# Key and value projections interleaved in two 64-row tiles of TensorE

## The chip, the cores and the metric

The program runs on one core of one Trainium2 chip. The metric is device time in microseconds (us) of one execution. Engines are named as the profile names them: PE is TensorE's matmuls, PEld its weight loads, DVE VectorE, ACT ScalarE, POOL GpSimd, SP the engine that issues most DMAs.

## The reference, cut to what matters

A perceiver block on 128 query rows of width 256: cross attention over 12544 context rows (16 heads of 16 columns), then a small causal attention without softmax, then a top-1 mixture of experts. The change lies in the cross attention:

```python
q = x_norm @ Wq.T; k = ctx @ Wk.T; v = ctx @ Wv.T          # ctx: 12544 x 256
dot = q_h @ k_h.T / 4                                      # per head, 128 x 12544
out = softmax(dot, axis=-1) @ v_h                          # per head, 128 x 16
x = x + out @ Wo.T + bo
```

## The kernel before, in words

The context is streamed in 49 chunks of 256 rows. Nine chunks at the head and eight at the tail are written out; the 32 between run in a loop whose body holds four chunks and runs eight times (`chunks`). Each engine has its own program, in the order written; semaphores are the only link.

Products are done in halves: `ctx_hi`, `wk_hi`, `wv_hi` are fp16 roundings, `ctx_lo`, `wk_lo`, `wv_lo` the fp16 rests, and a projection is hi·hi + hi·lo + lo·hi. For chunk c, PE's program has in order:

- four tiles of scores (`pe_scores`, L484), i = 0, 1 first. One tile is 8 matmuls of 128 columns, in pairs: one on rows 0 to 63 of the array, one on rows 64 to 127, into two PSUM banks of `s_ps`. Tile i needs the exponentials of tile i-2 done, since `s_ps` holds two tiles;
- keys of chunk c+2 into bank `k_ps` (`pe_keys`, L447): two groups of six matmuls on all 128 rows, 256 columns each;
- values of chunk c+1 into bank `v_ps` (`pe_values`, L463): the same size, two groups of six;
- scores i = 2, 3;
- weighted sums (`pe_weighted`, L499): tiles 2, 3 of chunk c-1 and 0, 1 of chunk c, 64 matmuls in all, each on a column strip of the array, accumulated in `o_ps`.

ACT makes the exponentials `weights_f` of a scores tile (L677), `ctx_hi` of chunk c+3 (L653) and `k_hi` (L659), both after the second exponential. DVE makes `k_lo` from `k_ps` and `k_hi` (L726), then `v_st` from `v_ps` (L735), then in some chunks splits expert weights (L831, L834). POOL makes `ctx_lo` (L406). SP stacks `k_hi` and `k_lo` into `kst` by DMA and loads context and expert weights. `kst` of chunk c+2 is first read two chunks later.

In the names of the rows below a number after a buffer is dropped, so `ctx_hi` stands for four buffers, `k_hi` for two.

Of the kernel before, what the change touches and what calls it, by code (L numbers as in the profile page):

```python
# [30 lines left out]
P = 128  # L31
T = 128
D = 256
KT = D // P
# [7 lines left out]
AHEAD = 2  # L42
# [10 lines left out]
TILE = P // 2  # L53
# [51 lines left out]
def perceiver_kernel(nc, x, ctx_t, wq, wk, wv, wo, bo, w1, b1c, b1v, w2, b2, wg, m1, m2, consts, out):  # L105
    with ExitStack() as ctx:
# [56 lines left out]
        ctx_hi = [ssb(f"ctx_hi{i}", [P, KT, CH], FP16) for i in range(RING)]  # L163
        ctx_lo = [ssb(f"ctx_lo{i}", [P, KT, CH], FP16) for i in range(RING)]
        k_hi = [ssb(f"k_hi{i}", [P, KT, CH], FP16) for i in range(KBUF)]
        k_lo = [ssb(f"k_lo{i}", [P, KT, CH], FP16) for i in range(KBUF)]
# [11 lines left out]
        wk_hi = ssb("wk_hi", [P, KT, D], FP16)  # L178
        wk_lo = ssb("wk_lo", [P, KT, D], FP16)
        wv_hi = ssb("wv_hi", [P, KT, D], FP16)  # L180
        wv_lo = ssb("wv_lo", [P, KT, D], FP16)
# [52 lines left out]
        k_ps3 = k_ps[:, :].rearrange("p (m k) -> p m k", m=KT)  # L234
        v_ps3 = v_ps[:, :].rearrange("p (t d) -> p t d", t=KEYT)
# [201 lines left out]
        def pe_keys(pe, s, c, k, m):  # L437

            b = c.ring(k)
            if m == 0:  # L440
                pe.wait_ge(s("ctx_lo"), c.n(k + 1))
                if c.has(k - 1):
                    pe.wait_ge(s("k_lo"), c.n(k))
            n = 0
            for w, src in ((wk_hi, ctx_hi), (wk_hi, ctx_lo), (wk_lo, ctx_hi)):
                for e in range(KT):
                    mm = nc.tensor.matmul(k_ps3[:, m, :], w[:, e, m * P:(m + 1) * P], src[b][:, e, :],  # L447
                                          start=(n == 0), stop=(n == 5))
                    n += 1
            if m == KT - 1:  # L450
                mm.then_inc(s("keys"), 1)

        def pe_values(pe, s, c, k, t):
# [12 lines left out]
            if t == KEYT - 1:  # L466
                mm.then_inc(s("values"), 1)

        def pe_scores(pe, s, c, i):

            t, half = i // 2, i % 2
            b = c.ring(0)
            key0 = t * P
            if i == 0:
                pe.wait_ge(s(f"stack{c.parity(0)}"), 16 * NDMA * c.fills(0))
            if not c.has(-1) and i < 2:
                pe.wait_ge(s(("q_st_a", "q_st_b")[i]), 1)
            if c.has(0 if i >= 2 else -1):
                pe.wait_ge(s("weights"), Q4 * c.n(0) + (i - 1))
            for j in range(NPAIR // 2):  # L480
                p = half * (NPAIR // 2) + j
                for a in range(2):
                    rows = slice(TILE * a, TILE * a + TILE)
                    mm = nc.tensor.matmul(s_ps[half][:, a * 512 + j * T:a * 512 + (j + 1) * T],  # L484
                                          kst[b][rows, p, key0:key0 + P], q_st[rows, p, :], start=True, stop=True)
            mm.then_inc(s("scores"), 1)
# [102 lines left out]
        def pe_pass(pe, s, first):  # L589


            pe_clear([0, 1] * (WARM if first else 1))
            c = Chunk(0)
            if first:
                pe.wait_ge(pro("cleared"), CLEARED)
                pe_first_keys(pe)
                pe.wait_ge(pro("q_first"), 1)
                pe_turn_queries(pe, pro, q_first, q_tp_first)
                pe_warm(2)
                pe_keys(pe, s, c, 1, 0)  # L600
                pe.wait_ge(pro("q_st_a"), 1)
                pe.wait_ge(pro("q_st_b"), 1)
                pe.wait_ge(pro("kst_first"), 16)
                pe_first_max(pe)
                pe_keys(pe, s, c, 1, 1)
                pe.wait_ge(pro("wv_lo"), 1)
                pe_values(pe, s, c, 0, 0)
                pe.wait_ge(pro("q_rep"), 2)
            else:
                for k in range(2):  # L610
                    for m in range(KT):
                        pe_keys(pe, s, c, k, m)
                pe_values(pe, s, c, 0, 0)
            pe.wait_ge(s("row_max"), 1)
            pe_turn_queries(pe, s)
            if first:
                pe_clear([0, 1])
            pe_values(pe, s, c, 0, 1)

            def body(c):  # L620
                final = c.it is None and c.u == NCH - 1
                if not final:
                    for i in (0, 1):
                        pe_scores(pe, s, c, i)
                if c.has(AHEAD):
                    for m in range(KT):
                        pe_keys(pe, s, c, AHEAD, m)
                if c.has(1):
                    for t in range(KEYT):
                        pe_values(pe, s, c, 1, t)  # L630
                if not final:
                    for i in (2, 3):
                        pe_scores(pe, s, c, i)
                if c.has(-1):
                    for i in (2, 3):
                        pe_weighted(pe, s, Chunk(c.u - 1, c.it), i)
                if final:
                    for i in (2, 3):
                        pe_scores(pe, s, c, i)
                for i in (0, 1):  # L640
                    if c.it is None and c.u == NCH - 2:
                        pe_scores(pe, s, Chunk(NCH - 1), i)
                    pe_weighted(pe, s, c, i)
            chunks(pe, body)
            for i in (2, 3):
                pe_weighted(pe, s, Chunk(NCH - 1), i)
# [32 lines left out]
        def act_pass(act, s, first):  # L679
            c = Chunk(0)  # L680
# [33 lines left out]
            def body(c):  # L714
                for i in range(Q4):
                    act_weights(act, s, c, i)
                    if i == 1 and c.has(AHEAD + 1):
                        act_ctx_hi(act, s, c, AHEAD + 1)
                    if i == 1 and c.has(AHEAD):
                        act_keys(act, s, c, AHEAD)  # L720
            chunks(act, body)

# [7 lines left out]
        def dve_values(dve, s, c, k):  # L730
            b = c.ring(k)
            dve.wait_ge(s("values"), c.n(k + 1))
            if c.has(k - RING):
                dve.wait_ge(s("weighted"), Q4 * c.n(k - RING + 1))
            nc.vector.tensor_scalar(v_st[b][:, :, :, 0:HD], v_ps3.rearrange("p t (h d) -> p t h d", h=H),  # L735
                                    1.0 / GROWN, None, ALU.mult)\
              .then_inc(s("v_ready"), 1)
# [44 lines left out]
        def dve_pass(dve, s, first):  # L782
            c = Chunk(0)
# [31 lines left out]
            dve_values(dve, s, c, 0)  # L815

            def body(c):
                if c.has(AHEAD):
                    dve_keys(dve, s, c, AHEAD)
                if c.has(1):  # L820
                    dve_values(dve, s, c, 1)
                if first and c.it is None and 3 <= c.u < HEAD:
                    dve_centring(dve, c.u - 3)
                if first:
                    dve_experts(dve, c)
# [658 lines left out]
```

## Time and profile before

| what | value |
|---|---|
| median of three runs | 332.36 us (331.58, 332.36, 335.02) |
| profiled execution, its own time | 331.24 us |
| span of the profiled execution | 329.4 us |
| PE busy | 318.8 us, 97% of the span |
| ACT busy | 251.8 us, 76% |
| DVE busy | 146.5 us, 44% |
| share of PE in the chain that ended last | 91% |

The span runs from the first instruction to the last of the profiled execution; the rest of its own time lies around that. A busy PE is one with a matmul in flight, which is not the same as one that streams columns all the time: matmuls overlap, and the time from one start to the next tells more than the duration of one.

### The profile page before, as it was taken

Reading aid. Unit: us, or ns where it says so; the run is one execution under the profiler, and the core shown is the slowest. Engines: PE = TensorE matmul, PEld = TensorE weight load, DVE = VectorE, ACT = ScalarE, POOL = GpSimd, SP = SyncE. Lnnn points to the kernel's source line nnn. Section 1 sums busy time; section 2 is a strip of 40 time slices with the busy share of each in tenths; the row PEclk is TensorE's granted clock in tenths of the full one; section 3 lists DMA queues with packets and bytes.
Section 4 is the critical chain, followed back from the end, with each engine's and each line's share of the span. In section 5 each row is a group of like instructions: output and inputs, shape, how many; then the busy total and the mean of one; then the engine's idle time right before and its main releaser. Section 6 shows DMA issues by size and latency. Waiting matters only on the chain.

```text
span 329.4 us, 14778 instructions
## 1 busy us (share of the span) xinstructions
PE 318.8 (97%) x6281; PEld 259.1 (79%) x6284; DVE 146.5 (44%) x292; ACT 251.8 (76%) x321; POOL 66.0 (20%) x73
## 2 busy tenths in 40 slices
PE   8899999999999999999999999999999999989894
PEld 3678888888888888888888888888888888757462
DVE  7531484835535334445254262344442444434671
ACT  5688888888888888888888888888888888841130
POOL 7421212212121211212121211212121211002000
PEclk9999999999999999999999999999999999999999
DMA  6567745537454373373454543633723744109300
GB/s 184 160 191 234 240 170 175 199 103 255 142 210 138 100 257 109 112 254 99 149 202 140 192 160 110 241 125 96 270 82 130 238 134 174 50 2 356 158 2 23
DMA packets 35702, 52.43 MB, mean 159 GB/s; under 512 B 6740, under 2 KB 26964, under 8 KB 33620
## 3 DMA queue, kind: packets, MB, share of 16 engines
q1 hardware_dynamic: 35380, 51.76, 47.3%
q8 instruction: 24, 0.39, 0.5%
q10 hardware_dynamic: 288, 0.20, 0.2%
q14 instruction: 10, 0.08, 0.1%
HBM read 32.52 MB, written 0.13 MB: 99 GB/s over the span
## 4 chain that ended last, share of the span: by engine, by line
PE 91%; DVE 5%; ACT 1%; issue 1%; DVEq 0%; ACTq 0%
PE o_ps L499 27%; PE k_ps L447 21%; PE v_ps L463 19%; PE s_ps L484 16%; ACT weights_f L677 1%; PE v_ps L1401 1%; PE s_ps L1368 1%; DVE kst L787 1%; PE k_ps L1389 1%; DVE attn L1146 0%; PE s_ps L1316 0%; DVE hid_sum L1216 0%; PE o_ps L1284 0%; PE s_ps L1431 0%; PE s_ps L1284 0%
## 5 line engine op out<-in xcount | busy, mean ns | idle before, releaser
L677 ACT ACTIVATE weights_f<-s_ps 128x1024 f32<-128x1024 f32 x196 | 189.9, 1021 | 40.5 <-PE s_ps L484 39.9
L406 POOL TENSOR_TENSOR ctx_lo<-ctx_f,ctx_hi 128x512 f16<-128x512 f32 x49 | 56.7, 1156 | 209.6 <-ACT ctx_hi L653 208.0
L499 PE MATMUL o_ps<-weights_f,v_st 128*17 128x128 f32 x3136 | 95.7, 273 | 0.2 <-ACT weights_f L677 0.2
L726 DVE SCALAR_TENSOR_TENSOR k_lo<-k_ps,k_hi 128x512 f16<-128x512 f32 x49 | 33.8, 691 | 136.3 <-ACT k_hi L659 136.3
L499 PEld LDWEIGHTS o_ps<-weights_f,v_st 128*17 128x17 f32 x3136 | 81.1, 97 | 5.8 <-ACT weights_f L677 0.5
L484 PE MATMUL s_ps<-q_st,kst 64*128 64x128 f16 x1568 | 61.5, 217 | 0.5 <-ACT weights_f L677 0.4
L484 PEld LDWEIGHTS s_ps<-q_st,kst 64*128 64x128 f16 x1568 | 44.0, 94 | 21.9 <-issue 17.5
L447 PE MATMUL k_ps<-ctx_hi,wk_hi 128*128 128x256 f16 x192 | 37.1, 275 | 0.7 <-DVE k_lo L726 0.7
L463 PE MATMUL v_ps<-wv_hi,ctx_hi 128*128 128x256 f16 x196 | 37.4, 273 | 0.0
L463 PE MATMUL v_ps<-wv_lo,ctx_hi 128*128 128x256 f16 x196 | 37.4, 273 | 0.0
L463 PE MATMUL v_ps<-wv_hi,ctx_lo 128*128 128x256 f16 x196 | 37.4, 273 | 0.0
L447 PE MATMUL k_ps<-ctx_lo,wk_hi 128*128 128x256 f16 x192 | 36.6, 273 | 0.0
L447 PE MATMUL k_ps<-ctx_hi,wk_lo 128*128 128x256 f16 x192 | 36.6, 273 | 0.0
L735 DVE TENSOR_SCALAR v_st<-v_ps 128x512 f32<-128x512 f32 x49 | 33.4, 681 | 1.9 <-PE v_ps L463 1.9
L834 DVE SCALAR_TENSOR_TENSOR m_lo<-stage,m_hi 128x512 f32 (+1 forms) x48 | 32.6, 706 | 3.3
L653 ACT ACTIVATE ctx_hi<-ctx_f 128x512 f16<-128x512 f32 x49 | 30.9, 631 | 0.1
L659 ACT ACTIVATE k_hi<-k_ps 128x512 f16<-128x512 f32 x49 | 29.3, 599 | 1.4 <-PE k_ps L447 1.3
L831 DVE TENSOR_SCALAR m_hi<-stage 128x512 f32 (+1 forms) x48 | 18.8, 421 | 11.1 <-DMA stage<-in_m 11.0
L463 PEld LDWEIGHTS v_ps<-wv_hi,ctx_hi 128*128 128x128 f16 x196 | 19.1, 98 | 2.5
L463 PEld LDWEIGHTS v_ps<-wv_hi,ctx_lo 128*128 128x128 f16 x196 | 19.2, 98 | 2.2
L463 PEld LDWEIGHTS v_ps<-wv_lo,ctx_hi 128*128 128x128 f16 x196 | 19.2, 98 | 2.2
L447 PEld LDWEIGHTS k_ps<-ctx_lo,wk_hi 128*128 128x128 f16 x192 | 18.8, 98 | 2.2
(202 smaller groups left out, 166.2 us busy)
## 6 DMA issues: line engine op xcount, KB each, us to landing
ctx_f<-in_ctx_t SPq DMA_DIRECT2D x49, 256.0 KB, 2.8
kst<-k_hi SPq DMA_DIRECT2D x98, 128.0 KB, 2.1
stage<-in_m SPq DMA_DIRECT2D x12, 1024.0 KB, 5.0
kst<-k_lo SPq DMA_DIRECT2D x49, 128.0 KB, 2.1
m_sb<-in_m SPq DMA_DIRECT2D x4, 1024.0 KB, 8.5
w_sb<-in_w SPq DMA_DIRECT2D x1, 768.0 KB
stage<-in_wk SPq DMA_DIRECT2D x1, 256.0 KB, 3.0
wq_sb<-in_wq SPq DMA_DIRECT2D x2, 128.0 KB, 4.2
```

The costliest lines, as they stand in the source:

```text
L406: nc.gpsimd.tensor_tensor(ctx_lo[b][:, :, :], ctx_f[c.parity(k)][:, :, :], ctx_hi[b][:, :, :], ALU.subtract).then_inc(s("ctx_lo"), 1)
L447: mm = nc.tensor.matmul(k_ps3[:, m, :], w[:, e, m * P:(m + 1) * P], src[b][:, e, :], start=(n == 0), stop=(n == 5))
L463: mm = nc.tensor.matmul(v_ps3[:, t, :], src[b][:, e, t * P:(t + 1) * P], w[:, e, :], start=(n == 0), stop=(n == 5))
L484: mm = nc.tensor.matmul(s_ps[half][:, a * 512 + j * T:a * 512 + (j + 1) * T], kst[b][rows, p, key0:key0 + P], q_st[rows, p, :], start=True ...
L499: mm = nc.tensor.matmul(o_ps[half][PR * j:PR * j + VC, col:col + T], v_st[b][:, t, half * HH + h, :], weights_of(c, i)[:, w:w + T], start= ...
L653: nc.scalar.activation(ctx_hi[b][:, :, :], ctx_f[c.parity(k)][:, :, :], ACT.Copy).then_inc(s("ctx_hi"), 1)
L659: nc.scalar.activation(k_hi[c.parity(k)][:, :, :], k_ps3, ACT.Copy, scale=1.0 / GROWN)\
L677: nc.scalar.activation(weights_of(c, i)[:, :], s_ps[i % 2][:, :], ACT.Exp).then_inc(s("weights"), 1)
L726: nc.vector.scalar_tensor_tensor(out=k_lo[b][:, :, :], in0=k_ps3, scalar=1.0 / GROWN, in1=k_hi[b][:, :, :], op0=ALU.mult, op1=ALU.subtract ...
L735: nc.vector.tensor_scalar(v_st[b][:, :, :, 0:HD], v_ps3.rearrange("p t (h d) -> p t h d", h=H), 1.0 / GROWN, None, ALU.mult)\
L831: nc.vector.tensor_scalar(hi[:, a, :], stage[:, a, :], GROWN, None, ALU.mult).then_inc(pro("expert_hi"), 1)
L834: op = nc.vector.scalar_tensor_tensor(out=lo[:, a, :], in0=stage[:, a, :], scalar=GROWN, in1=hi[:, a, :], op0=ALU.mult, op1=ALU.subtract)
```

## The change

In every chunk that has a chunk c+2, the two projections become one function that is called twice, with a tile of scores behind each call. A matmul of 128 rows is cut into two of 64 rows. The first call (`part` 0) does keys on rows 0 to 63 and values on rows 64 to 127, one after the other in the program; the second call does keys on rows 64 to 127 and values on rows 0 to 63, and adds to what the first left in the banks. Keys and values write different banks. The second call waits for the semaphore `upper` that the last matmul of the first call raises. Both `keys` and `values` are raised at the end of the second call. ACT makes `k_hi` after the third exponential, not the second. DVE makes `v_st` before `k_lo`. The first two chunks' projections, made ahead of the loop, and the last chunk's values stay on 128 rows.

```diff
--- before.py
+++ after.py
@@ -466,6 +466,41 @@
             if t == KEYT - 1:
                 mm.then_inc(s("values"), 1)
 
+        def pe_projections(pe, s, c, part):
+
+            bk, bv = c.ring(AHEAD), c.ring(1)
+
+            def keys(m, n, a):
+                w, src = ((wk_hi, ctx_hi), (wk_lo, ctx_hi), (wk_hi, ctx_lo))[n // KT]
+                rows = slice(TILE * a, TILE * a + TILE)
+                return nc.tensor.matmul(k_ps3[:, m, :], w[rows, n % KT, m * P:(m + 1) * P], src[bk][rows, n % KT, :],
+                                        start=(part == 0 and m == 0 and n == 0), stop=(part == 1 and n == 3 * KT - 1),
+                                        skip_group_check=True)
+
+            def values(t, n, a):
+                src, w = ((ctx_hi, wv_hi), (ctx_hi, wv_lo), (ctx_lo, wv_hi))[n // KT]
+                rows = slice(TILE * a, TILE * a + TILE)
+                return nc.tensor.matmul(v_ps3[:, t, :], src[bv][rows, n % KT, t * P:(t + 1) * P], w[rows, n % KT, :],
+                                        start=(part == 0 and t == 0 and n == 0), stop=(part == 1 and n == 3 * KT - 1),
+                                        skip_group_check=True)
+
+            if part == 0:
+                pe.wait_ge(s("ctx_lo"), c.n(AHEAD + 1))
+                if c.has(AHEAD - 1):
+                    pe.wait_ge(s("k_lo"), c.n(AHEAD))
+                pe.wait_ge(s("v_ready"), c.n(1))
+            else:
+                pe.wait_ge(s("upper"), c.n(1))
+            for m in range(KT):
+                for n in range(3 * KT):
+                    k_mm = keys(m, n, part)
+                    v_mm = values(m, n, 1 - part)
+            if part == 0:
+                v_mm.then_inc(s("upper"), 1)
+            else:
+                k_mm.then_inc(s("keys"), 1)
+                v_mm.then_inc(s("values"), 1)
+
         def pe_scores(pe, s, c, i):
 
             t, half = i // 2, i % 2
@@ -623,12 +658,13 @@
                     for i in (0, 1):
                         pe_scores(pe, s, c, i)
                 if c.has(AHEAD):
-                    for m in range(KT):
-                        pe_keys(pe, s, c, AHEAD, m)
-                if c.has(1):
+                    pe_projections(pe, s, c, 0)
+                    pe_scores(pe, s, c, 2)
+                    pe_projections(pe, s, c, 1)
+                    pe_scores(pe, s, c, 3)
+                elif c.has(1):
                     for t in range(KEYT):
                         pe_values(pe, s, c, 1, t)
-                if not final:
                     for i in (2, 3):
                         pe_scores(pe, s, c, i)
                 if c.has(-1):
@@ -716,7 +752,7 @@
                     act_weights(act, s, c, i)
                     if i == 1 and c.has(AHEAD + 1):
                         act_ctx_hi(act, s, c, AHEAD + 1)
-                    if i == 1 and c.has(AHEAD):
+                    if i == 2 and c.has(AHEAD):
                         act_keys(act, s, c, AHEAD)
             chunks(act, body)
 
@@ -815,10 +851,10 @@
             dve_values(dve, s, c, 0)
 
             def body(c):
+                if c.has(1):
+                    dve_values(dve, s, c, 1)
                 if c.has(AHEAD):
                     dve_keys(dve, s, c, AHEAD)
-                if c.has(1):
-                    dve_values(dve, s, c, 1)
                 if first and c.it is None and 3 <= c.u < HEAD:
                     dve_centring(dve, c.u - 3)
                 if first:
```

PE's program of chunk 1 (`s_ps0` and `s_ps1` are the two halves of the heads, `kst1` the stacked keys of this chunk, `ctx_hi3` and `ctx_lo3` the context of chunk 3, `ctx_hi2` and `ctx_lo2` of chunk 2), from the end of the values to the weighted sums, before:

```order
L463 MATMUL v_ps<-wv_hi,ctx_hi2 128x256 x2
L463 MATMUL v_ps<-wv_lo,ctx_hi2 128x256 x2
L463 MATMUL v_ps<-wv_hi,ctx_lo2 128x256 x2
L484 MATMUL s_ps0<-q_st,kst1 128x128 [waits fast_weights]
L484 MATMUL s_ps0<-q_st,kst1 128x128 x7
L484 MATMUL s_ps1<-q_st,kst1 128x128 [waits fast_weights]
L484 MATMUL s_ps1<-q_st,kst1 128x128 x7
L499 MATMUL o_ps0<-weights_f2,v_st0 17x128 [waits fast_weights]
```

and now the same chunk from the end of the first call:

```order
L476 MATMUL k_ps<-ctx_lo3,wk_hi 128x256
L483 MATMUL v_ps<-wv_hi,ctx_lo2 128x256
L519 MATMUL s_ps0<-q_st,kst1 128x128 [waits fast_weights]
L519 MATMUL s_ps0<-q_st,kst1 128x128 x7
L476 MATMUL k_ps<-ctx_hi3,wk_hi 128x256 [waits fast_upper]
L483 MATMUL v_ps<-wv_hi,ctx_hi2 128x256
```

Keys and values alternate matmul by matmul, 12 pairs to a call, and one tile of scores (four pairs) stands between the first call and the wait for `upper`.

The first of these calls in chunk 1 begins with three waits together:

```order
L519 MATMUL s_ps1<-q_st,kst1 128x128 [waits fast_weights]
L519 MATMUL s_ps1<-q_st,kst1 128x128 x7
L476 MATMUL k_ps<-ctx_hi3,wk_hi 128x256 [waits fast_v_ready,fast_k_lo,fast_ctx_lo]
L483 MATMUL v_ps<-wv_hi,ctx_hi2 128x256
L476 MATMUL k_ps<-ctx_hi3,wk_hi 128x256
```

Before, the keys waited for `k_lo` and `ctx_lo`, and the values, 12 matmuls later, for `v_ready` (raised by `v_st`); now all three are waited for ahead of the keys.

ACT's program around the third exponential of a chunk (`weights_f2`) and the fourth (`weights_f3`), before:

```order
L677 ACTIVATE weights_f1<-s_ps1 128x1024 [waits fast_weighted,fast_scores]
L653 ACTIVATE ctx_hi1<-ctx_f1 128x512 [waits fast_values,fast_ctx_in1]
L659 ACTIVATE k_hi0<-k_ps 128x512 [waits fast_stack0,fast_keys]
L677 ACTIVATE weights_f2<-s_ps0 128x1024 [waits fast_weighted,fast_scores]
L677 ACTIVATE weights_f3<-s_ps1 128x1024 [waits fast_weighted,fast_scores]
```

and now:

```order
L713 ACTIVATE weights_f1<-s_ps1 128x1024 [waits fast_weighted,fast_scores]
L689 ACTIVATE ctx_hi1<-ctx_f1 128x512 [waits fast_values,fast_ctx_in1]
L713 ACTIVATE weights_f2<-s_ps0 128x1024 [waits fast_weighted,fast_scores]
L695 ACTIVATE k_hi0<-k_ps 128x512 [waits fast_stack0,fast_keys]
L713 ACTIVATE weights_f3<-s_ps1 128x1024 [waits fast_weighted,fast_scores]
```

`k_hi` moved behind one exponential; the waits of each instruction are the same.

## Rows read from the trace of the kernel before

**Rows 1.** The page, part 2 (40 slices): the granted clock in tenths.

```profile
PEclk9999999999999999999999999999999999999999
```

**Rows 2.** The page, part 4: the chain that ended last, by engine.

```profile
PE 91%; DVE 5%; ACT 1%; issue 1%; DVEq 0%; ACTq 0%
```

**Rows 3.** Timeline of PE, one loop chunk: start, time to the end, count.

```profile
151.13 0.62 PE L484 MATMUL s_ps<-q_st,kst 64*128 64x128 f16 x16
151.69 0.39 PE L447 MATMUL k_ps<-ctx_hi,wk_hi 128*128 128x256 f16 x2
...
153.01 0.38 PE L463 MATMUL v_ps<-wv_hi,ctx_hi 128*128 128x256 f16 x2
...
154.10 0.38 PE L463 MATMUL v_ps<-wv_hi,ctx_lo 128*128 128x256 f16 x2
154.41 0.62 PE L484 MATMUL s_ps<-q_st,kst 64*128 64x128 f16 x16
154.96 1.94 PE L499 MATMUL o_ps<-weights_f,v_st 128*17 128x128 f32 x64
156.84 0.34 PE L484 MATMUL s_ps<-q_st,kst 64*128 64x128 f16 x6
```

**Rows 4.** Timeline of PE, the first pair of that second scores group alone.

```profile
154.41 0.23 PE L484 MATMUL s_ps<-q_st,kst 64*128 64x128 f16 x2
```

**Rows 5.** Windows: an early and a late chunk: us, PE, PEld, DVE, ACT, POOL busy, clock, DMA.

```profile
26.21:31.91 5.70, 5.70 (x124) 4.82 (x120) 1.29 (x2) 4.88 (x7) 1.16 (x1) 1.00 0.72 209
...
271.46:277.16 5.70, 5.70 (x124) 4.82 (x121) 2.71 (x6) 4.88 (x7) 1.16 (x1) 1.00 0.74 254
```

**Rows 6.** Waits, 30 to 280 us: waiter, releaser, total us, times, longest.

```profile
PEld s_ps L484 <- issue: 15.2, 72, 0.2
...
PEld s_ps L484 <- ACT weights_f L677: 3.4, 16, 0.2
```

**Rows 7.** The page, part 5: weight loads of the keys, busy us, mean ns.

```profile
L447 PEld LDWEIGHTS k_ps<-ctx_lo,wk_hi 128*128 128x128 f16 x192 | 18.8, 98 | 2.2
```

**Rows 8.** Timeline of ACT, the same chunk.

```profile
151.57 1.94 ACT L677 ACTIVATE weights_f<-s_ps 128x1024 f32<-128x1024 f32 x2 [0.49 <-PE s_ps L484]
153.40 0.63 ACT L653 ACTIVATE ctx_hi<-ctx_f 128x512 f16<-128x512 f32 x1
153.91 0.60 ACT L659 ACTIVATE k_hi<-k_ps 128x512 f16<-128x512 f32 x1
154.85 1.94 ACT L677 ACTIVATE weights_f<-s_ps 128x1024 f32<-128x1024 f32 x2 [0.34 <-PE s_ps L484]
```

**Rows 9.** Timeline of DVE, the same chunk and the heavy chunk before it.

```profile
146.05 1.29 DVE L834 SCALAR_TENSOR_TENSOR m_lo<-stage,m_hi 128x512 f32 x2
...
154.55 0.69 DVE L726 SCALAR_TENSOR_TENSOR k_lo<-k_ps,k_hi 128x512 f16<-128x512 f32 x1 [3.26 <-ACT k_hi L659]
155.15 0.68 DVE L735 TENSOR_SCALAR v_st<-v_ps 128x512 f32<-128x512 f32 x1
```

**Rows 10.** Timeline of PE, DVE and PEld at the start of the stream (chunks 0, 1).

```profile
14.15 0.38 PE L463 MATMUL v_ps<-wv_hi,ctx_lo 128*128 128x256 f16 x2
...
14.57 0.69 DVE L735 TENSOR_SCALAR v_st<-v_ps 128x512 f32<-128x512 f32 x1 [0.29 <-PE v_ps L463]
...
20.18 0.23 PEld L484 LDWEIGHTS s_ps<-q_st,kst 64*128 64x128 f16 x8 [0.60 <-ACT weights_f L677]
```

**Rows 11.** The page, part 6, and the DMA view: issues, KB, median us to landing.

```profile
ctx_f<-in_ctx_t SPq DMA_DIRECT2D x49, 256.0 KB, 2.8
kst<-k_hi SPq DMA_DIRECT2D x98, 128.0 KB, 2.1
...
stage<-stage SPq DMA_DIRECT2D x1, 16.0 KB, 1.8
```

**Rows 12.** DMA queues at 40 to 65 us, then all of 90 to 250 us.

```profile
q8 instruction: 4, 0.07, 1.1%
...
q1 hardware_dynamic: 17191, 25.79, 48.5%
```

## The prediction, made before the changed kernel was run

> **What bounds the kernel now.** I read the chain of waits first. PE holds 91% of it [rows 2], so only what shortens PE's program, or makes PE wait, moves the end. The granted clock stands at nine tenths or more in every slice [rows 1] and at 1.00 in an early and a late chunk, each of which takes 5.70 us [rows 5]: that is 2.4 GHz throughout, and the chunk repeats itself.
>
> Next the timeline of PE in one chunk [rows 3], by starts, since durations overlap. Twelve key matmuls take 153.01 - 151.69 = 1.32 us, 110 ns each. The values follow with no gap, though the output bank changes and weights and context change places. The last two value matmuls start at 154.10 and would be done streaming at 154.32; the scores start at 154.41. So about 0.09 us pass with nothing started. A pair of scores runs every 56 ns: sixteen matmuls end after 0.62 us [rows 3], the first pair after 0.23 us [rows 4], and (0.62 - 0.23) / 7 = 0.056. Eight pairs then need 0.45 us, but the keys start 0.56 us after the scores, so 0.10 us are lost there too (one hundredth of it is the slow first pair). The same happens from scores to weighted sums (154.96 - 154.41 = 0.55) and from weighted sums to the next scores. Four times in a chunk, then, the tile shape changes (64-row pairs, full rows, 64-row pairs, column strips), and each time PE stands still for about 0.1 us.
>
> The list of waits says the same: weight loads of the scores stand idle 72 times for "issue" and 16 times behind an exponential, 88 in all, two per chunk over the 44 chunks of that stretch, none longer than 0.2 us [rows 6]. Those put down to ACT are as long as the others, so I take them for the same stop.
>
> ACT is 4.88 of 5.70 us busy in a chunk [rows 5], not the bound, but the next in line.
>
> **What the change does, part by part.**
>
> *Two of four stops go.* In a changed chunk scores, first call, scores, second call and scores all run as 64-row pairs. The stops between scores and keys (0.10) and between values and scores (0.09 to 0.10) have no place left; the two around the weighted sums stay. That is 0.20 us per chunk.
>
> *The projections themselves.* 24 matmuls of 110 ns become 24 pairs. The price of a pair is not in the trace. Lower bound: a score pair streams 128 columns in 56 ns, so 256 columns need twice the streaming, which is what a full matmul takes: 109 to 110 ns, a change of nothing. Upper bound: the two take turns, 219 ns. I take the lower: the score pairs are the nearest row, with both tiles writing two PSUM banks at once, as here. What they do not show is adding to what stands in both banks.
>
> The number of weight loads doubles. A load has 98 ns [rows 7] and does not show in the 110 ns steps of the keys, which load all rows, nor in the 56 ns pairs of the scores, which load two tiles in each; I add nothing for 24 more under pairs of 110 ns.
>
> *The wait for `upper`.* It is raised by the last matmul of the first call. The nearest row for the delay: the last value matmul starts at 14.15 + 0.11 = 14.26 and DVE, waiting for it alone, at 14.57 [rows 10], 0.31 us. Cover: after that matmul's start PE still streams it (0.11) and four pairs of scores (0.22), 0.33 us. So the wait is just hidden; ends: 0 and, if a weight load has to start cold behind it, 0.1 us per chunk. I take 0, by the row.
>
> *The three waits ahead of the first call.* I lay out a chunk from its first score: scores 0.46, first call to 1.77, scores tile, second call 1.99 to 3.30, last tile, one stop, weighted sums from 3.62, next chunk at 5.50. ACT [rows 8]: first exponential at 0.44, `ctx_hi` at 2.27, third exponential at 2.78, `k_hi` 0.92 later at 3.70 (its keys are there by 3.19 + 0.31 = 3.50), done at 4.30; fourth exponential 4.22 to 5.24. DVE [rows 9]: `v_st` 3.50 to 4.18, `k_lo` 4.33 to 5.02. They are wanted at the next first call, 5.50 + 0.46 = 5.96: 0.9 us to spare. The fourth exponential is wanted by the second score tile at 5.72, with 0.48 us to spare; before it was 156.79 against about 157.06, 0.27. So moving `k_hi` costs nothing, and exponentials come earlier by PE's clock. In heavy chunks the split work of DVE ends at 147.34 [rows 9], some 1.9 us into the next chunk; about 1 us later still leaves `v_st` free at 3.50.
>
> *SP's queue.* `k_hi` and `k_lo` come 0.9 us later, and behind them on SP the stack DMAs, the context load and the expert load. Stacks land 2.1 us after issue and loads 2.8 [rows 11]; the stack is read at 11.0 on this scale and is there by about 8.2. Covered by 2.8 us.
>
> *Chunk 0.* The first call waits for `v_st`, which runs 14.57 to 15.26 [rows 10], while PE could start at 14.93. The 0.35 us are not added: chunk 1 stood 0.60 us for an exponential till 20.18 [rows 10], and still stands there. So chunk 0 gains and loses nothing.
>
> **The sum.** 46 chunks (1 to 46) at 0.20 us are 9.2 us. The profiled execution took 331.24 us, so 322.0. It lies 1.1 below the median of the three runs and 0.3 below their lowest; by the median it would be 323.2. I forecast 322.5.
>
> **Rivals.**
>
> *A pair costs more than a full matmul (slower).* Place: the 24 pairs of a call, where two tiles add into two banks at once. It decides from 0.20 / 24 = 8 ns per pair, and over 11 ns the kernel is over 1% slower. Price by rows: at half a score pair more (28 ns) 331.2 - 9.2 + 46 x 24 x 0.028 = 353; taking turns, 442. Against it: the score pairs. For it: no row adds in two banks. Chance 0.07.
>
> *A weight load stands in line with each pair (slower).* Then 98 ns [rows 7] come on top of each: 331.2 - 9.2 + 46 x 24 x 0.098 = 430. Against it: key steps of 110 ns with loads of 98 ns on the same rows. Chance 0.01. The Trainium skill, "TensorE: Matmul & The Clock Gate", part 3, speaks for this rival: it lets a weight load overlap matmuls in flight only where the two go to different rows. The trace disagrees, by those 110 ns steps.
>
> *The loop no longer stays on chip (about the same).* Chunks of 240 PE instructions brought four instruction transfers in 25 us at the head, and none from 90 to 250 us, over seven jumps back [rows 12]. A changed chunk has 288, so the loop body grows from about 3.7 to 4.4 transfers (25 / 5.70 x 240 / 4 = 263 instructions in one). If it no longer fits, each jump back waits for a transfer; 16 KB land in 1.8 us [rows 11], with perhaps 0.6 hidden behind queued weighted sums: 7 x 1.2 = 8.4, total 330. Chance 0.06. The Trainium skill, "Runtime: NRT & Kernel Launch", "Instruction fetch mechanics", has a taken branch stall if its target lies outside two pages; the trace disagrees, as the loop already spans almost four and fetches nothing.
>
> *Part of the gain is eaten by waits.* `upper` exposed by 0.05 to 0.1 us per chunk, or `k_lo` late in heavy chunks: 2 to 5 us, total 324.5 to 327. The margin of `upper` is thinnest. Chance 0.12.
>
> *The stops do not go.* If a stop comes from a change of operands, not of tile shape, it stays: 331. Against it: keys to values shows none [rows 3]. Chance 0.04.
>
> **How the numbers follow.** The forecast has 0.70. Under 1% (3.3 us) no change can be told from none. Faster: forecast and eaten gain, 0.82; same: loop and stops, 0.10; slower: pairs and loads, 0.08. The range reaches from 320.5 (0.21 us in 47 chunks, off the lowest run) to 328.5 (gain eaten, counted from the median) and leaves out the pair, load, loop and stop cases, 0.18.
>
> **What would show it.** Right: chunks of 5.50 us; key and value starts a few ns apart and pairs every 110 ns; the idle time of PEld before scores only once per chunk; `k_hi` between third and fourth exponential; no instruction transfers in the loop. Wrong: pairs above 118 ns; a gap before the second call, released by `upper`; PE waiting for `k_lo` or `v_st`; transfers at each jump back; ACT without idle time.

## The result

The changed kernel takes 330.75 us (median of 20 runs, 327.65 to 335.41), the kernel before 331.64 us (20 runs on the same chip): ratio 0.9947, 95% interval 0.9924 to 0.997. The ratio and its interval go by fast runs alone: 15 of the changed kernel (mean 330.0 us; the other five took 333.5 to 335.4) and all 20 of the kernel before (mean 331.8). That is half a per cent faster where 2.8% was forecast, and it lies above the predicted range. The profiled execution took 331.09 us with a span of 329.3; before it was 331.24 and 329.4.

### The part that came as forecast

The windows of two chunks of the changed kernel, one early and one late in the loop, that answer to [rows 5] (columns: stretch, its length and PE's busy time, then PEld, DVE, ACT, POOL, the granted clock, the DMA share and GB/s):

```profile
93.68:99.19 5.51, 5.51 (x149) 4.90 (x146) 1.96 (x3) 4.77 (x6) 1.16 (x1) 1.00 0.39 115
154.24:159.75 5.51, 5.51 (x152) 4.89 (x144) 2.40 (x4) 4.77 (x6) 1.16 (x1) 1.00 0.38 119
```

A chunk of the loop has gone from 5.70 to 5.51 us at the same clock. The timeline of PE in the second of these chunks shows how (start, duration, line, operation, tiles, count); first the end of a scores tile and the first pair, then the end of the first call, the scores between the calls, and the beginning and end of the second:

```profile
154.35 0.62 PE L519 MATMUL s_ps<-q_st,kst 64*128 64x128 f16 x16
154.80 0.27 PE L476 MATMUL k_ps<-ctx_hi,wk_hi 64*128 64x256 f16 x1
154.81 0.27 PE L483 MATMUL v_ps<-wv_hi,ctx_hi 64*128 64x256 f16 x1
154.91 0.27 PE L476 MATMUL k_ps<-ctx_hi,wk_hi 64*128 64x256 f16 x1
...
156.00 0.27 PE L476 MATMUL k_ps<-ctx_lo,wk_hi 64*128 64x256 f16 x1
156.01 0.27 PE L483 MATMUL v_ps<-wv_hi,ctx_lo 64*128 64x256 f16 x1
156.11 0.39 PE L519 MATMUL s_ps<-q_st,kst 64*128 64x128 f16 x8
156.34 0.28 PE L476 MATMUL k_ps<-ctx_hi,wk_hi 64*128 64x256 f16 x1
...
157.66 0.39 PE L519 MATMUL s_ps<-q_st,kst 64*128 64x128 f16 x8
157.98 1.94 PE L534 MATMUL o_ps<-weights_f,v_st 128*17 128x128 f32 x64
```

From scores to keys are 154.80 - 154.35 = 0.45 us, the eight pairs and nothing else (0.56 before). Twelve pairs take 156.11 - 154.80 = 1.31 us, 109 ns each, which is what a matmul of 128 rows took [rows 3]. Between the calls are 156.34 - 156.11 = 0.23 us, four score pairs of 56 ns, so the wait for `upper` is hidden. The weighted sums start 0.32 us after the last scores tile, where the pairs need 0.23: this stop, 0.09 us, is left, as it was to be. ACT in the same chunk:

```profile
157.13 1.03 ACT L713 ACTIVATE weights_f<-s_ps 128x1024 f32<-128x1024 f32 x1
158.03 0.61 ACT L695 ACTIVATE k_hi<-k_ps 128x512 f16<-128x512 f32 x1
158.51 1.05 ACT L713 ACTIVATE weights_f<-s_ps 128x1024 f32<-128x1024 f32 x1
```

`k_hi` stands between the third and the fourth exponential. Of the chunks 1 to 46, 39 run within 0.1 us of 5.506; six are longer and told of next, and chunk 1 takes 5.73. 46 x (5.703 - 5.506) = 9.06 us, the forecast's 9.2.

### Where it was given back

PE's stream from the first scores to the start of the last weighted sum takes 277.11 us, before 277.05. So six chunks lost what the rest gained: chunk 2 takes 8.27 us, chunk 5 6.03, chunk 6 7.35, chunk 11 6.88, chunk 12 6.66 and chunk 44 6.93, together 42.12 - 6 x 5.51 = 9.1 us. The chain of waits says it at a glance (page, part 4; PE held 91% [rows 2]):

```profile
PE 70%; DMA 9%; DVE 7%; SPq 5%; issue 4%; ACT 4%; DVEq 0%; ACTq 0%
```

So does the list of waits from 30 to 280 us (engine, tile, line <- releaser: us in total, times, longest), which answers to [rows 6]:

```profile
DVE m_hi L867 <- DMA stage<-in_m: 27.8, 12, 5.5
PEld s_ps L519 <- issue: 7.4, 35, 0.2
PE k_ps L476 <- DVE k_lo L762: 3.9, 3, 1.7
PE s_ps L519 <- DMA kst<-k_lo: 2.0, 2, 1.5
PE o_ps L534 <- issue: 1.8, 2, 1.0
PEld s_ps L519 <- ACT weights_f L713: 1.5, 7, 0.2
```

The stops of 0.2 us of the weight loads before scores are 35 + 7 = 42 now, once per chunk (88 before). New are three stops of PE behind `k_lo`, two behind a stack, two in weighted sums for nothing that the profile names. And DVE stands 27.8 us for expert weights (11.0 before, by the same view).

**Behind `k_lo` (chunks 6, 12, 44: 1.84 + 1.15 + 1.42 = 4.4 us).** The chain through the first of them, in order of time (start, us, what):

```profile
37.33 0.62 ACT k_hi L695
37.97 0.53 SPq L324
38.54 1.96 SPq L324
40.54 0.60 SPq L324
41.18 0.59 SPq L319
41.81 7.75 DMA stage<-in_m
49.59 0.77 DVE m_hi L867 x2
...
51.68 0.60 DVE v_st L771
52.28 0.61 DVE k_lo L762
52.89 0.09 issue
52.98 0.27 PE k_ps L476
```

SP issues the stacks (L324), then the context load (L319), then the expert load. The load starts at 41.81 where it started at 37.83 before, 4.0 us later: 2.3 of it because chunk 3 itself began late (33.64 for 31.36, after the stops in chunk 2 that are told of next), 0.9 because `k_hi` is made later in the chunk and holds the stack and all that is queued behind it, and 0.8 because one issue takes 1.96 us where it took 1.16. It lands 7.75 us after that; the same load took 5.09 before, and the median of such loads is 5.1. DVE's order has the split of that load ahead of `v_st` and `k_lo`, so DVE stands 4.28 us with both behind it, and PE's first call starts 1.89 us after the last pair of scores, behind `k_lo`. The same happens at 85.15 us, where DVE has stood 5.48, and at 262, where it has stood 3.76; these two loads took 7.28 and 7.44 us to land (5.87 and 5.06 before).

**Behind the stack (chunks 2 and 5: 1.7 + 0.5).** The same chain shows the transfer that ended last for the third chunk's stack (start, time to landing):

```profile
27.08 6.52 DMA kst<-k_lo
```

It landed at 33.60, 6.52 us after its issue (4.06 before); the sixth's landed at 50.64, 5.25 us after (3.66 before). Before, these two stacks lay 1.7 and 3.1 us ahead of the scores that read them, in a loop chunk 4.7; now 3.3 in a loop chunk.

**In weighted sums (chunks 2 and 11: 1.0 + 1.3).** The timeline at the first (idle time before the group in brackets):

```profile
29.78 0.72 PE L534 MATMUL o_ps<-weights_f,v_st 128*17 128x128 f32 x16
31.28 0.83 PE L534 MATMUL o_ps<-weights_f,v_st 128*17 128x128 f32 x20 [0.78 <-issue]
...
33.64 0.56 PE L519 MATMUL s_ps<-q_st,kst 64*128 64x128 f16 x14 [1.52 <-DMA kst<-k_lo]
```

PE stands within a row of 64 equal matmuls, for nothing that the profile names. A transfer of instructions (queue q8) had started 2.8 us before PE went on, 2.2 us at the second stop. Counted over PE's records in the trace, its waits included, the stops stand ahead of instruction 960 and 3520, 2560 or ten times 256 apart; in the runs below stops of this kind stand at 960, 1216, 1473 or 1474 and 3520 or 3521, always 192 to 194 above a multiple of 256. In all twelve of them PE goes on 2.2 to 2.8 us after such a transfer has started. So the next piece of the program comes late. The two transfers did start late: by the same count some 140 and 210 instructions into their blocks, where most of the head start 30 to 60 in, and while bulk loads were under way (of the head's weights at the first stop, of expert weights at the second). The DMA share in the window from 26 to 32 us in 40 slices (tenths), the changed kernel first, then the kernel before:

```profile
DMA  9999676989998998958898999999999999888554
```

```profile
DMA  9298999999999989799555554222223325665458
```

Before, the rush is over at 29 us, and a block of PE lasts 256 / 240 of a chunk, about 6.1 us; now it lasts 256 / 288 of one, 4.9, and the rush goes on to 31.

The Trainium skill, "Runtime: NRT & Kernel Launch", "Instruction fetch mechanics", has code come in blocks of 256 instructions, fetched over a DMA queue while the engine runs the current one, and calls the cost of a crossing mostly hidden. The trace agrees with the block of 256; of being hidden it agrees for the other crossings and not for these two, which cost 1.06 and 1.27 us from start to start.

The second stop lies in the loop's first pass; in the seven passes behind that there is none of it. DMA queues from 93 to 249 us (packets, MB, share), to be held against the last of [rows 12]:

```profile
q1 hardware_dynamic: 17403, 25.95, 50.0%
```

### The profile page after: what moved, and what is told of

Same layout as the page of the kernel before. It is cut to its first block, busy times and chain, and to the rows that moved or that the text cites. A ratio compares the mean times of both kernels' runs of the same rounds, so it can differ in the third digit from the quotient of the medians.

```text
span 329.3 us, 16995 instructions
## 1 busy us (share of the span) xinstructions
PE 311.0 (94%) x7409; PEld 263.6 (80%) x7412; DVE 152.8 (46%) x292; ACT 247.8 (75%) x321; POOL 68.3 (21%) x73
## 4 chain that ended last, share of the span: by engine, by line
PE 70%; DMA 9%; DVE 7%; SPq 5%; issue 4%; ACT 4%; DVEq 0%; ACTq 0%
PE k_ps L476 28%; PE o_ps L534 21%; PE s_ps L519 11%; DMA stage<-in_m 7%; SPq L324 3%; ACT weights_f L713 2%; DMA kst<-k_lo 2%; PE v_ps L483 1%; PE v_ps L1437 1%; SPq L319 1%; PE s_ps L1404 1%; DVE m_hi L867 1%; DVE kst L823 1%; DVE v_st L771 1%; ACT k_hi L695 1%
## 5 line engine op out<-in xcount | busy, mean ns | idle before, releaser
L476 PE MATMUL k_ps<-ctx_hi,wk_hi 64*128 64x256 f16 x376 | 71.6, 270 | 4.2 <-DVE k_lo L762 3.9
L483 PE MATMUL v_ps<-wv_hi,ctx_hi 64*128 64x256 f16 x376 | 71.7, 271 | 0.0
L483 PE MATMUL v_ps<-wv_hi,ctx_lo 64*128 64x256 f16 x376 | 71.1, 269 | 0.0
L476 PE MATMUL k_ps<-ctx_lo,wk_hi 64*128 64x256 f16 x376 | 71.1, 269 | 0.0
L483 PE MATMUL v_ps<-wv_lo,ctx_hi 64*128 64x256 f16 x376 | 71.1, 269 | 0.0
L476 PE MATMUL k_ps<-ctx_hi,wk_lo 64*128 64x256 f16 x376 | 71.1, 269 | 0.0
L476 PEld LDWEIGHTS k_ps<-ctx_lo,wk_hi 64*128 64x128 f16 x376 | 35.3, 94 | 4.2
L476 PEld LDWEIGHTS k_ps<-ctx_hi,wk_lo 64*128 64x128 f16 x376 | 35.3, 94 | 4.2
L483 PEld LDWEIGHTS v_ps<-wv_lo,ctx_hi 64*128 64x128 f16 x376 | 35.3, 94 | 0.0
L483 PEld LDWEIGHTS v_ps<-wv_hi,ctx_lo 64*128 64x128 f16 x376 | 35.3, 94 | 0.0
L867 DVE TENSOR_SCALAR m_hi<-stage 128x512 f32 (+1 forms) x48 | 20.5, 454 | 27.8 <-DMA stage<-in_m 27.8
```

The lines of the kernel that those rows point to most:

```text
L476: return nc.tensor.matmul(k_ps3[:, m, :], w[rows, n % KT, m * P:(m + 1) * P], src[bk][rows, n % KT, :], start=(part == 0 and m == 0 and n ...
L483: return nc.tensor.matmul(v_ps3[:, t, :], src[bv][rows, n % KT, t * P:(t + 1) * P], w[rows, n % KT, :], start=(part == 0 and t == 0 and n ...
L867: nc.vector.tensor_scalar(hi[:, a, :], stage[:, a, :], GROWN, None, ALU.mult).then_inc(pro("expert_hi"), 1)
```

## The experiments

Theory: two stops in each chunk go and are worth 0.197 us; in the head, the loop's first pass and the tail, bulk loads, SP's queue and DVE's order leave less slack than a chunk of the loop shows, and seven stops in six chunks eat the gain. Rival A: the faster chunk itself is what cannot be kept up (ACT, or the transfers as a whole), so whatever is taken away, the time stays. Rival B: the edits that take the stops away shorten any kernel, and the change is worth nothing.

### The loads made small, in both kernels

Expert loads of 64 KB where 1 MB was loaded (most of the expert weights are left out), the head's weights spread over chunks 0 to 4, the centring of weights on DVE moved to chunks 6 and 7.

```diff
-            sp.dma_start(stage[:, :, :], m1[e]).then_inc(pro("experts"), 16)
+            sp.dma_start(stage[:, 0:2, 0:64], m1[e][:, 0:2, 0:64]).then_inc(pro("experts"), 16)
...
-                for dst, src in ((wo_sb[:, :, 0:D], wo), (w1_sb[:, :, :], w1), (w2_sb[:, :, 0:D], w2), (wg_sb[:, :, :], wg)):
+            for at, dst, src in ((0, wo_sb[:, :, 0:D], wo), (1, w1_sb[:, :, :], w1), (3, w2_sb[:, :, 0:D], w2), (3, wg_sb[:, :, :], wg)):
+                if c == at:
```

The changed kernel:

> The changed kernel with light traffic: each expert load brings 64 KB, not 1 MB (most of the expert weights are left out of the computation), and the bulk loads of the head (output, attention and gate weights, bias rows) are spread over chunks 0 to 4, with the centring on DVE put into chunks 6 and 7. Theory 1 (the 9.1 us lost in chunks 2, 5, 6, 11, 12 and 44 come from bulk transfers that collide with stacks, instruction transfers and DVE's expert splits): every changed chunk takes 5.51 us, no stop above 0.3 us between chunk 2 and chunk 47, total 321 to 323 us. Rival (the larger code or the later high keys cost this by themselves, whatever else is moved): stops of 1 to 3 us stay, total 328 to 332 us.

The kernel before with the same edits:

> The kernel before with the same light traffic as in the run of the changed kernel (64 KB expert loads, bulk loads spread; most expert weights left out). Theory 1: the kernel before had no stop from these transfers in its chunks, so its chunks stay at 5.70 us and its time within 0.5 us of 331.6. Rival (bulk transfers slow every version of the stream): it gains several us as well, to 325 to 328 us.

Measured: 324.51 us (323.1 to 324.9), ratio 0.9756, interval 0.9727 to 0.9784, for the changed kernel; 331.49, 0.9978 (0.9951 to 1.0006) for the one before, whose chunks stay at 5.70 us. Rivals A and B fall: with the loads out of the way the change is worth 7 us, and the kernel before does not notice them. The time is above the expected 321 to 323, as two longer stops are left: 1.4 us behind a stack in chunk 6, and 0.78 us at the first call of the loop's first chunk.

### The head's weights spread, splits as they were

The second half of the diff above alone, nothing left out.

> The changed kernel with only the bulk loads of the head spread over chunks 0 to 4 and the centring moved to chunks 6 and 7; expert loads of 1 MB as they are. Theory 1: chunk 2 loses its 2.76 us (no instruction transfer behind bulk, stack of chunk 3 in time), chunks 5, 6, 11, 12 and 44 keep what hangs on expert loads: 327 to 329 us. Rival (larger code or late high keys by themselves): no change, 330 to 331 us.

Measured: 329.62 us, 0.9933 (0.991 to 0.9956), between theory and rival, and not to be told from the changed kernel's 0.9947. The stop in chunk 2 is gone, and others take its place: chunk 6 takes 9.04 us. The waits from 30 to 280 us show that DVE still stands for expert weights and PE behind it:

```profile
DVE m_hi L869 <- DMA stage<-in_m: 24.5, 11, 5.1
PE k_ps L477 <- DVE k_lo L763: 2.8, 3, 1.7
```

### The splits a chunk later, alone and with the spread

Where DVE split a tensor one chunk behind its load, it now does so two chunks behind. For the first and the last of the four tensors that are loaded outside the loop, the load moves too: the first from chunk 3 to chunk 2 (its splits stay in chunks 4 and 5), the last from chunk 44 to 45. The cut shows the loop's part.

```diff
-            elif c.u >= 2:
+            elif c.u >= 3:
...
-                quarters = {2: (0, 1), 3: (2,), 4: (3,)}[c.u]
+                quarters = {3: (0, 1), 4: (2, 3)}[c.u]
```

Alone:

> The changed kernel with DVE's expert splits one chunk later behind their loads and nothing else; the bulk loads of the head stay in chunks 0 and 1. With the spread alone and both together this completes the square. Theory 1: PE's waits for low keys (4.4 us in the profiled run of the changed kernel) go, the instruction transfer and the stack of chunk 3 stay late: 326 to 328.5 us. Rival (the bulk loads of chunks 0 and 1 set all later delays): 329.5 to 331 us.

With the weights spread:

> The changed kernel with the bulk loads of the head spread and DVE's expert splits one chunk later behind their loads (in the loop in the third and fourth chunk of the body, not the second to fourth; at the head in chunks 4, 5 and 8; at the tail in chunks 43, 44, 47 and 48), so that DVE does not stand in line for a transfer. Nothing is left out. Theory 1, with the block of DVE as the larger part: no wait of PE for the low keys, 322 to 325 us, with an instruction transfer or a stack still late once or twice. Rival (the transfers themselves, not DVE's place in line): stops at the first loop pass and at the tail stay, 327 to 329 us.

Measured: alone 328.69 us, 0.9903 (0.987 to 0.9936); with the spread 326.11, 0.982 (0.9766 to 0.9874). Both are somewhat above what theory 1 expected, and the interval of the first overlaps that of the changed kernel. Waits of the first, 30 to 280 us:

```profile
PEld o_ps L536 <- issue: 3.0, 3, 1.5
PE o_ps L536 <- issue: 2.2, 3, 1.2
...
PE k_ps L478 <- DVE k_lo L764: 0.5, 1, 0.5
```

DVE no longer waits for expert weights at all, and PE's three long stops behind `k_lo` are one short one. What is left are three late pieces of the program, the longest 1.51 us at instruction 1473, where the changed kernel had no stop, and stacks that come up to 0.4 us late in chunks 2 and 3. So an edit that leaves PE's program alone moves the stops of the program from block to block; here the first expert load had moved to chunk 2. With the spread there are two of them (0.97 and 1.27 us) and stacks that come late in chunks 6 (1.31 us) and 47 (0.55).

### Halved loads, in both kernels

All expert loads of 1 MB in the stream in two halves one chunk apart, the other weights spread over chunks 0 to 8, splits two chunks behind, the centring at the tail. Nothing is left out.

```diff
-            sp.dma_start(stage[:, :, :], m1[e]).then_inc(pro("experts"), 16)
+            sp.dma_start(stage[:, 2 * a:2 * a + 2, :], m1[e][:, a, :]).then_inc(pro(f"experts{a}"), 16)
...
-        DOWN_AT = {3: 0, 6: 1, NCH - 8: 2, NCH - 5: 3}
+        DOWN_AT = {2: (0, 0), 3: (0, 1), 6: (1, 0), 7: (1, 1), NCH - 8: (2, 0), NCH - 7: (2, 1), NCH - 5: (3, 0), NCH - 4: (3, 1)}
```

The changed kernel:

> The changed kernel with every large load cut in halves that go out one chunk apart (expert loads of two times 512 KB, the attention weights of two times 384 KB), the other weights and bias rows spread over the nine chunks of the head, DVE's expert splits two chunks behind their loads, and the centring moved to the tail. Nothing is left out. Theory 1, in the form that a long transfer delays the instruction transfer and the stack that queue behind it: at most one stop over 0.5 us is left, changed chunks at 5.51 us, 321.5 to 324 us. Rival (what counts is the total traffic of the head and not the length of a burst): as with the late split, 325 to 327 us.

The kernel before:

> The kernel before with the same halved and spread loads, later splits and centring at the tail; control for the run of the changed kernel with them. Theory 1: the kernel before has nothing to win from it, chunks of 5.70 us throughout, 331 to 332.5 us. Rival (the new load plan is a gain by itself): 325 to 329 us.

Measured: 324.53 us, 0.9768 (0.9718 to 0.9818), and 331.56, 0.9991 (0.9975 to 1.0008). The first is above the expected 321.5 to 324 and just below the rival's 325. Two stops are left, 0.94 us at 70.94 behind `k_lo`, in chunk 10, and 0.46 at 80.23, at instruction 3520. The timeline of DVE ahead of the first:

```profile
66.17 3.47 DVE L878 SCALAR_TENSOR_TENSOR m_lo<-stage,m_hi 128x512 f16<-128x512 f32 x4
69.56 0.68 DVE L778 TENSOR_SCALAR v_st<-v_ps 128x512 f32<-128x512 f32 x1
70.17 0.67 DVE L769 SCALAR_TENSOR_TENSOR k_lo<-k_ps,k_hi 128x512 f16<-128x512 f32 x1
```

Four quarters of a split stand in one chunk there. A wait of 1.1 us for the load stands ahead of them, at 64.71 us, but most of the lateness is now DVE's own work: the four `m_lo` alone take 3.47 us.

### Those quarters in two chunks, in both kernels

```diff
-        SPLIT_AT = {5: (0, (0, 1)), 6: (0, (2, 3)), 8: (1, (0, 1, 2, 3)), ...
+        SPLIT_AT = {5: (0, (0, 1)), 6: (0, (2, 3)), 7: (1, (0, 1)), 8: (1, (2, 3)), ...
```

The changed kernel:

> The version with halved loads, and one edit more: the last down tensor of the head is split by DVE in two chunks (quarters 0 and 1 in chunk 7, 2 and 3 in chunk 8) where all four quarters stood in chunk 8. In the version with halved loads DVE was busy with four quarters until 69.5 us, v_st and k_lo of chunk 8 ended at 70.9, and PE's first call in chunk 9 stood 0.94 us. Theory (DVE's order sets that stop): it goes, the first call at the loop's entry starts within 0.2 us of the scores' end, and the time is 0.5 to 0.9 us below 324.5, 323.6 to 324.2. Rival (the load that DVE then waits for is late instead): the halved load is issued only one chunk ahead, DVE stands in chunk 7, and the stop moves to chunk 8 with 0.5 to 1.5 us; 324.5 to 325.5. Rival (register work at the loop's entry sets it): the stop stays at 0.9 us.

The kernel before with all of these edits:

> The kernel before the change with all edits of the version with halved loads and quarters apart (large loads in halves one chunk apart, weights spread over nine chunks of the head, splits two chunks behind their loads, the last down tensor's quarters in two chunks, centring at the tail). Theory (these edits only take away stops that the changed kernel has and the kernel before has not): chunks of 5.70 us throughout and the time of the kernel before, ratio 0.997 to 1.002; the version with the change then lies 0.2 us x 46 = 9.2 us, 2.8%, below it. Rival (the edits shorten any kernel): 0.985 or less.

Measured: 322.36 us (321.82 to 324.8), 0.9708 (0.9626 to 0.979), and 331.3 us, 0.9987 (0.9966 to 1.0009). The page of the first, part 4, and its waits from 30 to 280 us:

```profile
PE 92%; DVE 3%; ACT 1%; issue 1%; POOL 0%; DVEq 0%; ACTq 0%; POOLq 0%
```

```profile
PEld s_ps L526 <- issue: 8.6, 41, 0.2
PEld s_ps L526 <- ACT weights_f L720: 1.9, 9, 0.2
DVE m_hi L875 <- DMA stage<-in_m: 1.8, 2, 1.1
```

There is no row left in which PE waits for `k_lo`, a stack or its own program; from 16 to 281 us no two matmuls start more than 0.29 us apart. The time is 2.2 us below the version with halved loads where 0.5 to 0.9 were expected. In the streams of the two profiled executions 1.5 us of that can be seen: the stop at 80.23, at which nothing was aimed, went too. Another 1.7 us lie behind the stream, where the edit does nothing: the execution with halved loads had a granted clock of 0.50, the lower of TensorE's two levels, from 298.7 to 305.5 us (PE had been busy 12.6 of the 14.3 us before that), the other had 1.00 there. Between the two kernels with quarters apart, which differ by the change alone, lie 331.3 - 322.4 = 8.9 us: what the change is worth when nothing stands in its way. They ran on two chips; the ratios above, each against the kernel before on its own chip, say 2.8%. The first is the best version here, 2.9% below the kernel before.

### Two parts of the change undone

`k_hi` again after the second exponential, in the changed kernel:

```diff
-                    if i == 2 and c.has(AHEAD):
+                    if i == 1 and c.has(AHEAD):
```

> The changed kernel with high keys again behind the second exponential, as before the change; all else as changed. Keys now end with the second call, 3.49 us after the first score, so ACT stands before high keys and the third exponential starts at about 4.1, the fourth ends at about 5.9 us, past the 5.73 us at which the second score tile of the next chunk wants it. Theory: 0.2 us more in each of 46 chunks, chunks of 5.7 us, 335 to 341 us with the stops of the head. Rival (ACT has slack enough, and stacks issued earlier help): 326 to 331 us.

Measured: 339.85 us, 1.0242 (1.021 to 1.0274); chunks of 5.77 to 5.94 us in the loop after its first pass. Waits from 30 to 280 us:

```profile
ACT k_hi L695 <- PE k_ps L476: 41.3, 43, 1.1
PEld s_ps L519 <- ACT weights_f L713: 12.2, 39, 0.4
```

ACT stands 0.96 us per chunk for keys that are now done only at the end of the second call, and PE then stands for an exponential. So the new place of `k_hi` belongs to the change: without it the kernel is slower than before.

The scores tile between the calls taken away, in the version with halved loads:

```diff
                     pe_projections(pe, s, c, 0)
-                    pe_scores(pe, s, c, 2)
                     pe_projections(pe, s, c, 1)
+                    pe_scores(pe, s, c, 2)
                     pe_scores(pe, s, c, 3)
```

> The version with halved loads, with the two calls of the projections one behind the other and the two tiles of scores behind both, so that nothing stands between the last matmul of the first call and the wait for `upper`. Theory (the wait is 0.31 us from start to waiter, as the row of DVE's v_st showed, of which 0.11 is the matmul itself): 0.20 us per chunk come back, to 0.30 if the first weight load starts cold behind it, so chunks of 5.71 to 5.81 us and 46 x 0.20 to 0.30 = 9.2 to 13.8 us more than 324.5: 333.7 to 338.3. Rival (the wait costs nothing by itself, since what it waits for is done in order anyway): 324 to 325. Rival (the exponentials, which now get their third tile 1.5 us later, become the bound): ACT shows no idle time and chunks are above 5.9 us.

Measured: 348.2 us (348.01 to 348.78), 1.0476; chunks take 6.01 to 6.11 us, 6.07 on average in the loop. Timeline of PE and its weight loads at the wait, then the waits from 30 to 280 us:

```profile
150.00 0.27 PE L490 MATMUL v_ps<-wv_hi,ctx_lo 64*128 64x256 f16 x1
...
150.34 0.09 PEld L483 LDWEIGHTS k_ps<-ctx_hi,wk_hi 64*128 64x128 f16 x1 [0.34 <-PE v_ps L490]
...
150.34 0.28 PE L483 MATMUL k_ps<-ctx_hi,wk_hi 64*128 64x256 f16 x1
```

```profile
PEld k_ps L483 <- PE v_ps L490: 14.1, 41, 0.3
PEld s_ps L526 <- ACT weights_f L720: 12.7, 41, 0.4
```

From the last start of one call to the first of the next are 0.34 us where 0.11 are usual: the wait costs 0.23 us bare, inside the expected 0.20 to 0.30. The rest of the 0.56 us is a wait for an exponential, 12.7 / 41 = 0.3 us per chunk. That is half of the second rival: chunks are above 5.9 us, but ACT does show idle time, 50.4 us in 42 waits for scores. So ACT is not short of time; its third exponential starts later, as its scores now come behind both calls, and the fourth ends too late for the next chunk's second tile. Theory and rival were written down as alternatives, and each happened in part; the total of neither was right.

## Why the prediction was wrong

It missed by 330.75 - 322.5 = 8.2 us. By its own steps:

- **Two of four stops go, 0.20 us per chunk:** right. 0.197 us in the loop, and 8.9 us between the two versions without the other stops. The keys still take other operands than the scores ahead of them, and start with no stop, so the rival that puts the stop on a change of operands falls.
- **A pair costs what a full matmul does:** right, 109 ns; the rivals on pairs and on weight loads fall.
- **The wait for `upper` is just hidden by a tile of scores:** right, and narrow as said. Bare it costs 0.23 us.
- **`k_hi` moved costs nothing on ACT:** right in the chunk; its old place would cost about 9 us.
- **Chunk 0 "gains and loses nothing":** failed in its detail, with no harm. Chunk 0 takes 5.13 us for 4.89, as its first call waits for `v_st`, but chunk 1 then no longer stands for the exponential and takes 5.73 for 6.31. The two together gain 0.34 us where 0.20 were counted.
- **The three waits ahead of the first call, heavy chunks:** failed. "About 1 us later still leaves `v_st` free" took the splits' end from one chunk of the loop [rows 9] and let it move by 1 us. In chunks 6, 12 and 44 DVE was not late by its work but stood 4.3, 5.5 and 3.8 us for the load ahead of it. The row was there: the waits of before had `m_hi` behind its load for 11.0 us, 10 times, longest 3.3, and the step did not ask what becomes of this wait, with `v_st` and `k_lo` standing behind it, when the load itself goes out later. 4.4 us.
- **SP's queue, "covered by 2.8 us":** failed. Landings of 2.1 and 2.8 us are medians of the whole run [rows 11], and the cover is that of a quiet chunk. In the head single issues took up to 2.3 us and stacks 5.3 and 6.5 us to land, and the stack of chunk 3 had only 1.7 us to spare before. 2.2 us, and through the late start of chunk 3 a part of the 4.4 above.
- **The loop no longer on chip:** did not happen, but its neighbour, which had no term, did: in the head and the loop's first pass 20% more instructions (288 for 240) in a shorter chunk leave less time for each block, and two blocks came late. 2.3 us.
- **The rival "part of the gain is eaten by waits"** named `k_lo` in heavy chunks, so the place; it was priced at 2 to 5 us and lost 9.1.
- **The rival "the stops do not go", 331,** gave nearly the measured time, by luck: it is wrong in its mechanism. The total could not tell a change that does nothing from one whose gain is given back; the length of each chunk could.
- **The range:** its lower end does not follow from its terms. 47 chunks at 0.21 us off the lowest run of the three are 331.58 - 9.87 = 321.7, not 320.5. The measured time lies beyond the other end.

Open: why single DMA issues on SP take 1.1 to 2.3 us in the head, the loop's first pass and at the tail (up to 1.8 before), and why three expert loads took 7.3 to 7.8 us to land where the same ones took 5.1 to 5.9 before. The three causes were not removed one by one, since an edit to one moves the others (chunk 6 grew to 9.04 us when chunk 2 was mended), and how much each of the edits in the version with halved loads does was not measured. That bulk loads are what delays the instruction transfers rests on the times of both and on the runs in which moving the loads moved or ended the stops, not on a run that changed this alone.

## What to carry to other kernels

A gain per chunk is sized in the steady loop, but a cover has to be read at its thinnest place: list the slack of every wait for each chunk of the head, the first pass and the tail, before counting on it. Where a change makes a producer later, follow everything queued behind it in order, on the queue that issues its transfer too; here a stack 0.9 us later in its chunk held a 1 MB load, and an engine with a wait at the head of its order passed the load's lateness on to the matmuls. When a sound change measures as nothing, lay the chunk lengths of both traces side by side, and spread the bulk work before giving the change up: the same edits were worth nothing without the change and 8.4 us with it.

## What the chip showed beyond that

- Pairs of 64-row matmuls that both add into what stands in two banks run at 109 ns for 256 columns at a granted clock of 1.00, the full 2.4 GHz, with two weight loads of 94 ns in each and none of it to be seen.
- A change of tile shape stops TensorE by 0.09 to 0.10 us. The Trainium skill, "TensorEngine Tiling (Array Packing)", "Key Properties", says that a change of tiling mode drains the engine; the trace agrees, since taking out two changes per chunk brought 0.197 us.
- A loop body of 1152 matmuls and weight loads, four and a half blocks of 256, ran eight times, the last seven with no transfer of instructions; its first pass and the straight code around it fetch each block, and a late one stopped PE for 0.5 to 1.9 us, from one start to the next.
